# Attention block on eight cores: 48 instead of 80 projection pieces ahead of the first attention step

### What is the reference?

```python
# x: (4, 4096, 1024); 16 heads of 64; W_qkv (3072, 1024), W_o (1024, 1024)
Q, K, V = split(x @ W_qkv.T); Q, K = rope(Q), rope(K)
attn = softmax(where(causal, Q @ K.T / sqrt(64), -inf)) @ V
x = layernorm(x + attn @ W_o.T)
x_int = clip(round(x / scale), -127, 127)
x = layernorm(x + (x_int * scale) @ (ternary_weight - 1).T + bias)
```

### What does the change do?

The pieces ahead of the first step are 0 to 47 instead of 0 to 79. Pieces 48 to 79 are spread over steps 0 to 17, and pieces 80 to 119 over steps 18 to 71 instead of 0 to 71; from step 72 on nothing moves. Of pieces 48 to 79 the V pieces are still taken by ScalarE, the K and Q pieces now by VectorE. The first two loads of k_run, q_run and v_run are issued after pieces 39 and 43 instead of 46 and 60.

```diff
-UPFRONT = 80
-MARKS = [(0, ITEM0[UPFRONT]), (72, ITEM0[120]), (156, ITEM0[160]), (NSTEP, ITEM0[NOVER])]
+UPFRONT = 48
+MARKS = [(0, ITEM0[UPFRONT]), (18, ITEM0[80]), (72, ITEM0[120]), (156, ITEM0[160]), (NSTEP, ITEM0[NOVER])]
...
-ON_ACT = [p < 80 or (piece[0] == "T" and piece[1] >= 10) for p, piece in enumerate(PIECES)]
+ON_ACT = [p < UPFRONT or (p < 80 and piece[0] == "V") or (piece[0] == "T" and piece[1] >= 10) for p, piece in enumerate(PIECES)]
...
             for p in range(UPFRONT):
                 store_of(p)
-                if p in (46, 60):
-                    kv_load((46, 60).index(p))
+                if p in (39, 43):
+                    kv_load((39, 43).index(p))
```

### What did one profiled run look like?

The page is one execution under the profiler, slowest core; times in us unless marked ns, Lnnn a source line. Parts: engine busy times, 40 slices in busy tenths (PEclk is TensorE's granted clock), DMA queues, the critical chain, the costliest instruction groups (busy, mean ns, idle before and its releaser), DMA issues.

```text
span 891.4 us, 28669 instructions; the slowest of 8 cores (882.4 to 891.4 us)
## 1 busy us (share of the span) xinstructions
PE 802.0 (90%) x10752; PEld 359.3 (40%) x10752; DVE 454.4 (51%) x954; ACT 652.1 (73%) x854; POOL 20.6 (2%) x42
## 2 busy tenths in 40 slices
PE   3899999888999999899999999898989899899787
PEld 1346554433453444334553333333333333333333
DVE  1234532687575555543554443654643555544686
ACT  1323333576888788788888899789888889999475
POOL 4000000000000000000000000000000000000000
PEclk9999999998999999999999999999999999999999
DMA  8988745744364244532437627312341404411122
GB/s 135 149 177 201 146 120 125 166 100 107 117 148 153 80 139 96 173 101 80 124 81 210 144 90 250 143 47 104 126 136 62 150 2 149 150 49 50 48 72 95
DMA packets 49769, 106.81 MB, mean 120 GB/s; under 512 B 3939, under 2 KB 34787, under 8 KB 46052
## 3 DMA queue, kind: packets, MB, share of 16 engines
q1 hardware_dynamic: 44164, 83.90, 29.4%
q0 software_dynamic: 5472, 21.07, 15.0%
HBM read 96.67 MB, written 29.36 MB: 141 GB/s over the span
## 4 chain that ended last, share of the span: by engine, by line
PE 59%; ACT 15%; issue 11%; DVE 7%; DMA 6%; POOL 1%; DVEq 0%; ACTq 0%; SPq 0%; POOLq 0%
ACT exp_b L583 14%; PE pFl L394 14%; PE pFl L391 14%; PE pSC L444 13%; PE pV L468 11%; DMA w_v<-wvT 5%; PE pS L487 4%; PE pSC L391 2%; DMA q_run<-q_scr 1%; DVE mst L706 1%; PE pFl L424 1%; DVE s_odd L758 1%; DVE rcos L662 1%; DVE av_s L751 0%; DVE rsin L663 0%
## 5 line engine op out<-in xcount | busy, mean ns | idle before, releaser
L583 ACT ACTIVATE exp_b<-pSC 128x1024 bf16<-128x1024 f32 (+2 forms) x576 | 514.8, 949 | 83.9 <-PE pSC L444 80.8
L444 PE MATMUL pSC<-q_run,k_run 64*128 64x512 bf16 (+7 forms) x1280 | 194.7, 348 | 37.6 <-ACT exp_b L583 32.4
L468 PE MATMUL pV<-exp_b,v_run 128*32 128x512 bf16 (+7 forms) x2560 | 168.8, 349 | 15.7 <-DVE exp_b L783 13.9
L444 PEld LDWEIGHTS pSC<-q_run,k_run 64*128 64x128 bf16 x1280 | 60.0, 93 | 196.2 <-issue 192.4
L487 PE MATMUL pS<-exp_b,ones_s 128*32 128x512 bf16 (+7 forms) x1280 | 109.0, 345 | 0.0
L468 PEld LDWEIGHTS pV<-exp_b,v_run 128*32 128x32 bf16 x2560 | 46.6, 95 | 88.2 <-issue 76.1
L662 DVE TENSOR_TENSOR rcos<-kraw,cs_b 128x1024 bf16<-128x1024 bf16 (+1 forms) x64 | 35.7, 558 | 86.4 <-ACT kraw L526 50.7
L394 PE MATMUL pFl<-x_T,w_k 128*32 128x512 bf16 x1024 | 69.1, 384 | 2.0 <-issue 2.0
L391 PE MATMUL pFl<-x_T,w_k 128*128 128x512 bf16 x256 | 58.7, 390 | 13.2 <-DMA x_T<-x_kvT 11.0
L526 ACT CAST kraw<-pFl 128x512 bf16<-128x512 f32 x48 | 28.0, 586 | 57.0 <-PE pFl L391 53.7
L394 PE MATMUL pFl<-w_v,x_T 128*32 128x512 bf16 x1024 | 68.6, 386 | 0.0
(11 more groups left out here) (102 smaller groups left out, 732.8 us busy)
## 6 DMA issues: line engine op xcount, KB each, us to landing
x_T<-x_kvT POOLq DMA_DIRECT2D x8, 1024.0 KB, 10.6
k_scr<-krot SPq DMA_DIRECT2D x32, 256.0 KB, 4.3
v_scr<-v_stg SPq DMA_DIRECT2D x8, 1024.0 KB, 5.8
y<-x_own SPq DMA_DIRECT2D x16, 512.0 KB, 5.5
k_run<-k_scr SPq DMA_DIRECT2D x8, 1024.0 KB, 5.4
v_run<-v_scr SPq DMA_DIRECT2D x8, 1024.0 KB, 7.5
out<-y SPq DMA_DIRECT2D x16, 512.0 KB, 2.9
k_run<-k_scr SPq DMA_DIRECT2D x8, 768.0 KB, 4.9
```

The costliest lines, as they stand in the source:

```text
L444: mm = te.matmul(pSC[u % 2][:, e * 512 + off:e * 512 + off + nc_], k_run[bi][r, t * 128:(t + 1) * 128], q_run[bi][r, c0:512], start=True, ...
L468: mm = te.matmul(pV[quad:quad + 32, c0:512], v_run[bi][:, w0:w0 + 32], exp_b[u % 4][:, hh * 512 + off:hh * 512 + off + nc_], start=(n == 0 ...
L583: sc.activation(exp_b[u % 4][:].rearrange("p (e c) -> p e c", e=2)[:, :, 0:w], pSC[u % 2][:].rearrange("p (e c) -> p e c", e=2)[:, :, 0:w] ...
```

### How long did it take before?

| | |
|---|---|
| median of 3 runs | 896.82 us (896.39 to 899.86) |
| profiled execution, its own time | 892.98 us |
| its span (slowest core) | 891.4 us |
| PE busy | 802.0 us (90%) |
| ACT busy | 652.1 us (73%) |
| DVE busy | 454.4 us (51%) |

### What was predicted before the run?

TensorE was taken to bound the kernel, except in the first attention slot, where it idles. Gains of 11, 4 and 3 us (-18) plus 9 us of waiting gave -9 us, 888 us, range 877 to 901 us.

### What happened to the run time?

The edit cost 1.7% of the run time.

The changed kernel takes 913.78 us, the median of 4 runs (908.70 to 918.71), against 898.11 us for the kernel before in the same comparison. The ratio is 1.0172, with a 95% interval of 1.012 to 1.0225: it is slower. The profiled execution took 908.70 us by itself and has a span of 906.9 us on its slowest core.

What follows compares the result with a forecast made beforehand.

Steps and rivals of the forecast that it cites:

- The opening ends 55.5 us sooner: Opening projections: 32 pieces, 256 items at 0.217 us each, leave, so the first attention slot starts 55.5 us earlier.
- The items come back at the same price, and quarters cost nothing: Steps 0 to 18: the 256 items return as four 32-column matmuls each, 0.22 us an item, some 56 us.
- Of the idle time about 11 us get filled: First attention slot, 150 to 240 us: of TensorE's 13.5 us idle, about 11 get filled.
- A third piece in a step waits for VectorE, 9 us: Steps with 14 items and two banks: a third piece waits behind VectorE's masks and rotations, 1 us in nine steps.
- Late loads: First attention slot: loads named only beside exponentials and masks as alternating with TensorE's products; no size of their own.
- The clock gives 4 us back: First attention slot: the granted clock's 5% of 76.5 busy us gives about 4 us back.
- Slot 1 fills 3 us: Slot 1: about 71 items of chunks 4 and 5 move in from slot 0, filling perhaps 3 us more.
- The way to a slower kernel that the forecast named: K and Q steps: VectorE limits, each 2.5 us longer; 22 us lost against 18 won, 901 us; slower over 0.5%: 0.14.

### Why was the prediction wrong?

The forecast was 888 us, 9 us won; measured were 15.4 us lost (0.0172 of 898 us). **The main cause is that two banks shared by nearly two pieces a step put VectorE's takes on TensorE's path.** TensorE waited 11.0 us for them, mean of eight cores, and with those takes on ScalarE alone the kernel took 898.80 us, 1.0028 of the kernel before instead of 1.0172, 12.9 us less. The forecast had priced these waits nearly right, at 9 us; what it had wrong was the gain set against them. The second cause is the loads of k_run and q_run, issued behind stores that wait for VectorE's rotations: issued one step earlier they gave 0.0058 alone and 0.0078 (7.0 us) on top of the first repair. With both repairs the kernel took 891.23 us, 0.9950 of the kernel before.

Point by point:

- *The opening ends 55.5 us sooner.* It ended 50.0 us sooner (159.2 to 109.2 us to the first exponential, means of eight cores). The 32 pieces did go, but the first step waited 4.4 us for q_run, which nothing hides when only 8 pieces follow the last Q of chunk 1: its store took 9.37 us and the load 6.58 us. The forecast had no term for it. The Trainium skill, "DMA: Bandwidth & Descriptors", section "Two DMAs through the same engine are not ordered", says that a transfer which reads what another wrote must be issued only after the first one's semaphore. The kernel keeps to that, and what happens otherwise no run here shows: in its trace the load's issue follows the store's landing by 0.2 us, so the two latencies add.
- *The items come back at the same price, and quarters cost nothing.* That held. Idle time and clock loss taken off, steps 0 to 17 grew from 37.1 to 75.4 us for 176 more items, 0.218 us each.
- *Of the idle time about 11 us get filled.* **This is the step that failed.** It counted the idle time as a hole that items fill. TensorE's idle time in the 24 steps of the first slot went from 12.0 up to 23.4 us, mean of eight cores. Without the 11.0 us for VectorE's takes, which the forecast priced as a term of their own, it is 12.4 us: in sum nothing was filled. The waits for masks and exponentials did shrink, from 8.7 to 4.2 us, but those for q_run grew from 2.9 to 6.0 us and short ones of other kinds from 0.2 to 2.1 us. With the takes on ScalarE and the loads a step earlier, the idle time of these steps was still 10.0 us, 2.0 less than before, and the kernel won 4.5 us where the forecast had 18 before its charge for the takes.
- *A third piece in a step waits for VectorE, 9 us.* The mechanism was right and the size nearly: 11.0 us. With the moved pieces' rotations cut to 16 columns, VectorE had 11.8 us less work and the wait halved to 5.5 us. With the takes in ScalarE's order, which has them one step earlier, VectorE had 10.3 us less and the wait was 0.6 us. So the amount of VectorE's work, which the forecast named, is one part of the reason, and the take's place in the order is another.
- *Late loads.* The forecast knew of loads only as one of the old waits. Waits for q_run went from 2.9 to 10.3 us (4.4 at the first step, 6.0 later). A load stood in its queue behind a store that waited up to 12.1 us for VectorE's rotation of a piece; issued a step earlier, the loads left 0.3 us of the 6.0. It is the place in the queue and not VectorE's load that costs: with the takes on ScalarE the later waits stayed at 6.0 us, and with the short rotations they rose to 7.8 us.
- *The clock gives 4 us back.* It took more instead: in the first slot the time lost to it went from 2.5 to 8.3 us, in the whole kernel from 9.5 to 18.2 us. That it follows the waits is shown by the repairs: 13.8 us lost with the takes moved and 11.8 us with both. Part of it fell into idle time and cost nothing: TensorE's busy time, mean of eight cores, grew by 2.1 us, from 797.3 to 799.4.
- *Slot 1 fills 3 us.* Its idle time fell by 4.3 us, from 9.0 to 4.7.

The mean span of the eight cores grew by 14.1 us (887.5 to 901.6) where 9 were to be won, a miss of 23.1 us. The idle time that was not filled is 11.4 us of it (0.4 us more instead of 11 less), TensorE's busy time 6.1 us (2.1 more instead of 4 less), the end of the opening 5.5 us and the takes 2.0 us; slot 1 and the slots after it were 1.9 us better. The way to a slower kernel that the forecast named, VectorE as the limit of the K and Q steps, was right in kind and not in size: it put 22 us on those waits, which took 11.0 us, and came to 901 us since it still counted 18 us as won.

### What carries over to other kernels?

Idle time of an engine is not room until each new step has been walked through: which buffer the next piece needs, which engine frees it, and what that engine does first. When more pieces go into a step, let them be taken by an engine whose order reaches them at once; a bank for each piece of the step might do as well, which no run here tried. And look at what else waits in the same queue: a load behind a store that waits for another engine's result is as late as that result.

### What did the runs show of the hardware?

The longest waits were paid twice. After VectorE's late take the granted clock was down, in the changed kernel's windows:

```profile
144.00:147.00 3.00, 0.00 (x0) 0.00 (x0) 2.52 (x10) 0.00 (x0) 0.02 (x1) 0.68 0.95 169
147.00:151.00 4.00, 3.13 (x28) 0.95 (x32) 1.36 (x3) 1.06 (x2) 0.00 (x0) 0.50 0.97 188
152.00:168.00 16.00, 12.37 (x228) 5.81 (x220) 12.61 (x29) 5.91 (x9) 1.05 (x2) 1.00 0.46 89
```

TensorE had been idle since 142.96 us. From 147 to 151 us it was granted 0.50, which is 1.2 of 2.4 GHz, and the 12 matmuls of three items behind the wait took 1.47 us, 0.49 us an item instead of 0.217. From 152 us on, with TensorE at work, the clock was full again, and it stayed so through a shorter wait for a take, 2.5 us from 153.9 us on. The Trainium skill, "TensorE: Matmul & The Clock Gate", section "What's actually happening", says that the slow clock is the engine's default and that activity is what lifts it; the trace agrees, with 0.50 behind the 4.92 us of idleness and 1.00 in the busy stretch after it. The wait of 4.92 us so cost more than itself, and a slot that was meant to be fuller ran at a lower clock than before: the time lost to it in the first slot went from 2.5 to 8.3 us.
